# Gated delta-rule decoder layer on eight cores: Gram rows spread through device memory, a scan that stays in SBUF, five work banks

## Chip, cores and metric

The program runs once on all 8 cores of one Trainium2 chip. Its time is the device time of the slowest core in microseconds; less is better. Each of four sequences is shared by two cores, and each core gives out 256 of the 512 tokens.

## What is computed

One decoder layer in fp32: a gated delta-rule attention, a linear cross-attention over a context of 1024 rows and a gated feed-forward block. The change touches the first alone. Cut to what matters:

```
q, k, v = silu(causal_conv4(x @ W*))          # 16 heads of 128; k times 128 ** -0.5
a = sigmoid(x @ Wa); beta = sigmoid(x @ Wb)   # a: one decay for each row of the state
for t in range(512):                          # state St: 128 x 128 for each head
    err = St @ k_t - v_t
    St = a_t[:, None] * St - (beta_t * err)[:, None] * k_t[None, :]
    o_t = St @ q_t
```

The decay a differs from channel to channel and the update of one position enters all later ones, so within a stretch of positions the errors e_t are found one after the other. What the error of position t adds to a later position s is e_t times the product of keys k_t . k_s (a row of the Gram matrix, the same number for every channel) times the product of the decays between them (one number for each channel).

## The kernel before

**Tiles and stages.** Channels of the value side lie on the 128 partitions; heads and positions lie along the rows. The sequence is four windows of 128 positions (`NWIN`), a window four groups of 32 (`NG`), a group four chunks of 8 (`NCK`, `CH`): 16 groups, 64 chunks. In windows 0 and 1 only errors are needed (`width` 1); in windows 2 and 3 each key column has a query column beside it (`width` 2) and everything read for a later position is twice as wide. `slab(block, w)` (L512) issues the scan of window w together with the projections, convolutions and gates of window w + 1; slab -1 is a projection alone, and beside the scan of window 3 the context products run instead of a projection. Then comes the token phase (from L1607), which the change leaves alone.

**Order.** Each engine's order is written out: `SLOTS` (L78) lists for a group the slot "enter" and, for each chunk, eight steps and a node; `in_slots` (L550) walks it on every engine and gives each slot its scan work and a number of ticks of the other work (`TICKS`). An engine never overtakes its own order; it waits on semaphores of the others. `GRAM_AT` (L146), `PACK_AT` and `SPREAD_AT` set the slots of the key products. PSUM results of the scan go through a ring of `NWORK` = 3 banks (`bank`, L649): TensorE fills the next one when the one three tiles back is emptied by ScalarE or VectorE.

**One chunk on VectorE.** `start_chunk` (L1367) decays what the earlier state gives and subtracts the values. Then `step` (L1419) runs 7 or 8 times: multiply the decayed Gram row by the error column, the same for all later columns (`tmp`, L1430), and subtract it from the later errors and outputs (`EO`, L1435). The decayed Gram row of the next step, `decayed_gram` (L1400, its instruction is L1411), is a product of the row in PSUM and of the decays in `dec`; it is issued between the two, so no wait falls between them without work, except at the last step. `node` (L1461) ends the chunk: the errors are scaled (`decay_updates`, L1451 to L1458), TensorE transposes them (L832), ScalarE takes them out (L1093, `UTs`), TensorE multiplies them by the products with later chunks (L841), and VectorE takes that off the next chunk (L1479, L1491). At a group's end the same goes through L803 and L1383, and the new group's reading of the state comes through L792 and L1351.

**How a Gram row reaches all partitions.** `make` issues a `gram8` product for each chunk (L757): head and key on the partitions. ScalarE copies it out (`mg8`, L1093), GpSimd masks the blocks of other heads (`mask`, L1242), and `spread` (L807) multiplies, step by step, a matrix `sel8` of ones and zeros by the masked rows; every partition of the PSUM tile `gb` (two banks) then holds the row. This is the group L820, some 15 products in fp32 for a chunk of either width, each shown as two instructions.

**Decays in a chunk.** `decays_in_chunk` (L1186, its instruction is L1195) has GpSimd build all products of decays within a chunk by eight dependent multiplications, one chunk at a time, after `gb_free` of the chunk before.

**SyncE.** The queue of SyncE (L578 on) issues the weight loads for the projections, each after `ag_full` of the head two before, the beta rows that go through device memory (`spread_betas`), and in the last slab the output weights, the context and its weights.

## Time and profile before

| what | value |
|---|---|
| median of 3 runs (lowest, highest) | 1334.11 us (1321.96, 1340.36) |
| the profiled execution, its own time | 1324.27 us |
| its span on the slowest core (2 of 0 to 7) | 1322.6 us |
| spans of the eight cores | 1309.9 to 1322.6 us |
| granted TensorE clock, mean of die 0 and of die 1 | 0.834 and 0.848 |
| TensorE matmul busy | 1076.9 us, 81% |
| TensorE weight load busy (overlaps) | 946.3 us, 72% |
| VectorE busy | 858.4 us, 65% |
| ScalarE busy | 334.4 us, 25% |
| GpSimd busy | 544.6 us, 41% |
| bytes moved by DMA | 101.12 MB |

The span is cut here into the start (0 to 95 us), the scans of windows 0 and 1 (95 to 340, 340 to 585), of windows 2 and 3 (585 to 900, 900 to 1180), and the token phase. A busy share close to one would tell of an engine that is never waited for by anything but itself; here no engine comes to that, and what counts is who waits for whom. Columns of a stretch read: its bounds, its length, then for each engine busy us and instructions, then the granted clock as a share of full speed.

### The profile page before, as it was taken

To read this page: it belongs to the slowest core of one execution; us is meant where nothing else is said; L and a number is where in the kernel's file an instruction comes from. 1 tells how busy PE (TensorE), PEld (TensorE's weight loads), DVE (VectorE), ACT (ScalarE), POOL (GpSimd) and SP (SyncE) were. 2 spreads that over 40 slices of the span, in tenths; PEclk is the share of its full clock that TensorE was granted. 3 is DMA by queue.
4 is the path that set the end of the run, shared out by engine and by line. 5 is a ranking of instruction groups with operands and counts; after the bars stand their busy time and mean duration, and the time that the engine had idled before them with its cause. 6 is when DMAs were issued, how large, how long until landed. Compare 5 with 4: busy or idle time off the path is not lost. (4 is left out here: it accounts for less than half of the span.)

```text
span 1322.6 us, 19181 instructions; the slowest of 8 cores (1309.9 to 1322.6 us)
## 1 busy us (share of the span) xinstructions
PE 1076.9 (81%) x6300; PEld 946.3 (72%) x6300; DVE 858.4 (65%) x2743; ACT 334.4 (25%) x994; POOL 544.6 (41%) x1160
## 2 busy tenths in 40 slices
PE   3767779888798888898877877779879898767898
PEld 3757778778788887787776776667768787635584
DVE  3767688676877867688597787754566465732321
ACT  2443132322323322223132231112212231202110
POOL 1245456455455645445354244343444434300000
PEclk9988687867888976687698887689988798858899
DMA  5943122131323322032131221032100000036500
GB/s 133 257 125 120 49 72 73 52 116 41 120 80 120 121 80 81 32 120 81 40 120 41 81 80 32 1 105 88 56 9 9 1 0 1 13 114 188 187 0 16
DMA packets 32210, 101.12 MB, mean 76 GB/s; under 512 B 3376, under 2 KB 19952, under 8 KB 26352
## 3 DMA queue, kind: packets, MB, share of 16 engines
q1 hardware_dynamic: 31248, 98.33, 22.8%
q10 hardware_dynamic: 864, 1.57, 0.4%
q8 instruction: 51, 0.84, 0.3%
q14 instruction: 47, 0.39, 0.1%
HBM read 99.34 MB, written 0.56 MB: 76 GB/s over the span
## 5 line engine op out<-in xcount | busy, mean ns | idle before, releaser
L1195 POOL TENSOR_TENSOR dec<-dec,A 128x16 f32<-128x16 f32 (+7 forms) x512 | 192.9, 377 | 35.1
L1307 DVE SCALAR_TENSOR_TENSOR z<-ybuf,chan_s,z 128x128 f32<-128x128 f32 x480 | 186.5, 436 | 23.7 <-ACT carry L980 22.4
L1242 POOL TENSOR_TENSOR mg<-mg,mask 128x128 f32<-128x128 f32 (+1 forms) x64 | 36.5, 570 | 393.3 <-ACT mg L1093 393.3
L1430 DVE TENSOR_TENSOR tmp<-DG,EO 128x240 f32<-128x240 f32 (+7 forms) x480 | 160.7, 335 | 25.2 <-DVE EO L1435 0.9
L694 PE MATMUL qkvb<-xnT,wt 128*128 128x128 f32 (+1 forms) x1088 | 165.7, 309 | 12.1 <-DMA wt<-in_wall 10.7
L820 PE MATMUL gb<-mg,sel 128*128 128x240 f32 (+7 forms) x960 | 168.5, 325 | 7.6 <-DVE DG L1411 5.3
L820 PEld LDWEIGHTS gb<-mg,sel 128*128 128x128 f32 x960 | 161.5, 230 | 18.3 <-issue 7.6
L1435 DVE TENSOR_TENSOR EO<-EO,tmp 128x240 f32<-128x240 f32 (+7 forms) x480 | 166.4, 347 | 2.2
L694 PEld LDWEIGHTS qkvb<-xnT,wt 128*128 128x128 f32 x1088 | 153.9, 221 | 17.3 <-DMA wt<-in_wall 11.3
L1411 DVE TENSOR_TENSOR DG<-gb,dec 128x256 f32<-128x256 f32 (+7 forms) x480 | 124.1, 259 | 17.2 <-PE gb L820 16.9
L694 PE MATMUL ag<-xnT,wt 128*128 128x128 f32 x672 | 102.4, 306 | 0.0
L694 PEld LDWEIGHTS ag<-xnT,wt 128*128 128x128 f32 x672 | 94.4, 218 | 2.4 <-issue 1.1
L1242 POOL TENSOR_TENSOR mL<-mL,mask 128x128 f32<-128x128 f32 (+2 forms) x71 | 55.4, 783 | 77.5 <-ACT mL L1093 77.5
L832 PE MATMUL work<-ident,u 128*128 128x128 f32 x64 | 19.7, 351 | 79.9 <-DVE u L1451 75.2
L792 PEld LDWEIGHTS work<-kbq,Sk 128*128 128x128 f32 x480 | 82.7, 272 | 0.0
L792 PE MATMUL work<-kbq,Sk 128*128 128x64 f32 (+1 forms) x480 | 82.5, 348 | 0.0
L858 PE MATMUL work<-Kn,UT 32*128 32x128 f32 x448 | 76.9, 320 | 0.0
L1093 ACT ACTIVATE mg<-work 128x128 f32<-128x128 f32 (+1 forms) x64 | 21.0, 329 | 213.7 <-PE work L757 213.7
L832 PEld LDWEIGHTS work<-ident,u 128*128 128x128 f32 x64 | 9.3, 158 | 88.3 <-DVE u L1451 71.6
L858 PEld LDWEIGHTS work<-Kn,UT 32*128 32x128 f32 x448 | 64.9, 219 | 9.6 <-issue 5.5
L757 PE MATMUL work<-kbq,kC 128*128 128x128 f32 (+1 forms) x192 | 59.5, 399 | 7.7 <-POOL U L1145 2.4
L1479 DVE TENSOR_TENSOR tmp<-work,dec 128x128 f32<-128x128 f32 (+1 forms) x48 | 17.1, 357 | 73.8 <-PE work L841 73.8
(226 smaller groups left out, 1882.3 us busy)
## 6 DMA issues: line engine op xcount, KB each, us to landing
wt<-in_wall SPq DMA_DIRECT2D x32, 1280.0 KB, 6.8
wt<-in_wall SPq DMA_DIRECT2D x24, 768.0 KB, 6.0
Wgu<-in_wgu SPq DMA_DIRECT2D x2, 2816.0 KB, 26.8
bbc<-beta_rows SPq DMA_DIRECT2D x4, 1024.0 KB, 5.9
EO<-in_wall SPq DMA_DIRECT2D x4, 768.0 KB, 8.9
OG<-in_wall SPq DMA_DIRECT2D x4, 768.0 KB, 10.5
G<-in_wo SPq DMA_DIRECT2D x12, 256.0 KB, 2.6
W<-in_w SPq DMA_DIRECT2D x3, 1024.0 KB, 12.1
```

The source lines that it names most:

```text
L694: last = mm(out, wbufs[h % NBUF][:, k, wgt, :], xnT[:, k, first:], start=(k == 0), stop=(k == KT - 1))
L757: last = mm(out[:, i * P * qw:(i + 1) * P * qw], keys[:, i * n:(i + 1) * n, :], view(kbq, of_group(G) * 2 + (i * n * TS + t_to) * qw, [TS ...
L792: last = mm(out[:, o * qw * TS:(o + 1) * qw * TS], Sk[:, h % 4, h // 4, :], view(kbq, of_group(G) * 2 + h * TS * qw, [1, TS * qw]), start= ...
L820: last = mm(view(gb, (n % 2) * COLS + at, [1, NH * wd]), view(sel8, t, [0, P]), view(mg8, (N % 2) * 256 + s, [qw * CH, NH], [1, wd]), star ...
L832: last = nc.tensor.transpose(out[:, i * P:(i + 1) * P], src, ident[:])
L858: last = mm(out[:, i * DK:(i + 1) * DK], UT32[rows, i, :], Kn[rows, i, :], start=True, stop=True)
L1195: ins = nc.gpsimd.tensor_tensor(row(t, 1, m), row(t + 1, 0, m), view(A, of_group(G) + ck * CH + t + 1, [TS, NH], [0, m]), ALU.mult)
L1242: nc.gpsimd.tensor_tensor(dst, dst, own, ALU.mult).then_inc(masked, 1)
L1307: ins = nc.vector.scalar_tensor_tensor(zj, ybuf[:, s, j, tap:tap + P], chan_s[:, h, j * TAPS + tap:j * TAPS + tap + 1], zj, ALU.mult, ALU.add)
L1411: ins = tt(view(DG, t % 2 * NH * 2 * CH, *dims(QW * m)), view(gb, n % 2 * COLS + at, *dims(wd)), view(dec, ck % 2 * NH * DECAYS + DECAY_AT ...
L1430: mark = chain.mark(tt(tm, view(DG, t % 2 * NH * 2 * CH, [pitch, NH], [1, wd]), view(EO, e0, [QW * TS, NH], [0, wd]), ALU.mult))
L1435: ins = tt(rest, rest, tm, ALU.subtract)
```

## The change

- **Gram products.** `gram8` goes; `diag` takes its place: all four chunks of a group at once at step 1 of chunk 2 of the group before (`DIAG_AT`), the same products, but stored with the keys of eight positions for all heads on the partitions. ScalarE copies 128x512 (one or two per group) to `stage`; no mask follows.
- **Rows through device memory.** SyncE stores `stage` to `raw_rows` (`rows_to_memory`), waits for it, gathers with 7 or 8 DMAs from device memory to device memory the runs on the block diagonal (`pack_rows`), and at each node loads a chunk's packed rows to all 128 partitions (`spread_rows`, two slots `gs`): 560 columns at width 1, 1152 at width 2. SyncE now walks the same slots as the other engines; its weight loads stand at ticks, and waits for VectorE (`ec_final`) stand between them.
- **Decaying the rows.** GpSimd multiplies a chunk's rows in place by the decay products, one instruction for a chunk (`decayed_rows`, at step 5 of the chunk before). `spread`, `sel8`, `gb`, `decayed_gram` and `DG` go. `step` keeps its two instructions with a wait between them.
- **Decay products** are made for two chunks at a time (`decays_of_half`): eight multiplications of twice the columns for two chunks; those from the chunk's start stand in `F`.
- **Banks.** The two PSUM banks of `gb` go to the ring: `NWORK` = 5.
- Before the first scan, slab -1 ends with `diag` 0, its copy, the store, the gather and two spreads.

```diff
-GRAM_AT = {("step", 0, 1): ("gram8", 0, 1), ("step", 1, 0): ("gram8", 0, 2), ("step", 1, 3): ("gramL16", 0, 0),
-           ("step", 1, 5): ("gramL8", 0, 2), ("step", 2, 0): ("gram8", 0, 3),
-           ("step", 3, 1): ("gram8", 1, 0), ("step", 3, 5): ("gramL8", 1, 0)}
-PACK_AT = ("step", 2, 3)
-SPREAD_AT = 3
+GRAM_AT = {("step", 1, 3): ("gramL16", 0, 0), ("step", 1, 5): ("gramL8", 0, 2), ("step", 3, 5): ("gramL8", 1, 0)}
+PACK_AT = ("step", 2, 0)
+DIAG_AT = ("step", 2, 1)
+ROWS_OUT_AT, ROWS_PACKED_AT = ("step", 2, 2), ("step", 2, 3)
+DECAYS_AT, DG_AT = 2, 5
+NSLOT = 2
...
-NWORK = 3
+NWORK = 5
...
+                def rows_to_memory(G):
+
+                    sp.wait_ge(work_by["A"], ring.count(("diag", G, groups_width(G) - 1)))
+                    qw = groups_width(G)
+                    n = qw * COLS
+                    sp.dma_start(raw_rows[:, 0:n + qw], stage[:, 0:n + qw]).then_inc(rows_out, 16)
+
+                def pack_rows(G):
+
+                    sp.wait_ge(rows_out, 16 * (G + 1))
...
+                    for t in range(steps_of(qw)):
+                        m = ROW(t) * qw
+                        src = bass.AP(raw_rows.tensor, t * pitch + t * qw + 1, [[P * qw, NCK], [CH * (pitch + qw), NH], [1, m]])
+                        dst = bass.AP(packed_rows.tensor, G % 2 * NCK * 2 * ROWS + qw * ROW_AT[t], [[2 * ROWS, NCK], [m, NH], [1, m]])
+                        sp.dma_start(dst, src).then_inc(rows_packed, 16)
+
+                def spread_rows(N):
+
+                    G, ck = divmod(N, NCK)
...
+                    if ck == 0:
+                        sp.wait_ge(rows_packed, 16 * rows_before(G + 1))
+                    if N >= NSLOT:
+                        sp.wait_ge(ec_final, N - NSLOT + 1)
+                    sp.dma_start(gs[:, N % NSLOT, 0:n], packed_rows[G % 2, ck, 0:n].partition_broadcast(P)).then_inc(rows_in[N % NSLOT], 16)
...
+                    if slot == ROWS_OUT_AT and G + 1 < NGT:
+                        rows_to_memory(G + 1)
+                    if slot == ROWS_PACKED_AT and G + 1 < NGT:
+                        pack_rows(G + 1)
+                    if slot[0] == "node" and N + NSLOT < NGT * NCK:
+                        spread_rows(N + NSLOT)
...
+                def decays_of_half(half):
+
+                    G, j = divmod(half, NCK // 2)
+                    if half >= 2:
+
+                        pool.wait_ge(node_ready, 2 * half - 2)
+                    if half:
+                        pool.wait_ge(dg_ready, 2 * half)
+                    a = lambda t, m: view(A, of_group(G) + j * 2 * CH + t, [CH, 2], [TS, NH], [0, m])
+                    row = lambda t, i, m: view(D, ROW_AT[t] + i, [ROWS, 2], [ROW(t), NH], [1, m])
+                    for t in range(CH - 2, -1, -1):
+                        mul(row(t, 1, ROW(t) - 1), row(t + 1, 0, ROW(t) - 1), a(t + 1, ROW(t) - 1))
...
+                def decayed_rows(N):
+
+                    qw = groups_width(N // NCK)
+                    pool.wait_ge(rows_in[N % NSLOT], 16 * (N // NSLOT + 1))
+                    n = ROW_AT[steps_of(qw)]
+                    g = view(gs, N % NSLOT * 2 * ROWS, [qw, n], [1, qw])
+                    nc.gpsimd.tensor_tensor(g, g, view(D, N % 2 * ROWS, [1, n], [0, qw]), ALU.mult).then_inc(dg_ready, 1)
...
-                    mark = chain.mark(tt(tm, view(DG, t % 2 * NH * 2 * CH, [pitch, NH], [1, wd]), view(EO, e0, [QW * TS, NH], [0, wd]), ALU.mult))
-                    if t + 1 < GSTEPS:
-                        decayed_gram(g, ck, t + 1)
-                    dve.wait_ge(dve_chain, mark)
+                    chain.link(tt(tm, view(gs, N % NSLOT * 2 * ROWS + QW * ROW_AT[t], [QW * ROW(t), NH], [1, wd]),
+                                  view(EO, e0, [QW * TS, NH], [0, wd]), ALU.mult))
```

## Rows read from the trace of the kernel before

**Rows 1.** Busy time by stretch: the scans of windows 0, 1, 2, 3.

```profile
95.00:340.00 245.00, 200.97 (x1305) 188.67 (x1306) 179.43 (x664) 67.79 (x220) 134.41 (x306) 0.79 0.24 78
340.00:585.00 245.00, 211.56 (x1386) 197.27 (x1385) 188.26 (x652) 74.05 (x237) 124.22 (x280) 0.80 0.25 91
585.00:900.00 315.00, 254.42 (x1442) 225.46 (x1441) 235.92 (x705) 76.29 (x216) 140.50 (x287) 0.79 0.19 66
900.00:1180.00 280.00, 233.78 (x1275) 199.78 (x1273) 164.96 (x492) 59.89 (x144) 112.66 (x196) 0.85 0.11 33
sum 1085.00, PE 900.74 PEld 811.19 DVE 768.56 ACT 278.02 POOL 511.80; mean PE 225.18 PEld 202.80 DVE 192.14 ACT 69.50 POOL 127.95
```

**Rows 2.** Waits of VectorE, 95 to 1180 us: total us, times, longest.

```profile
DVE tmp L1479 <- PE work L841: 73.8, 41, 9.6
DVE oc L1514 <- PE work L887: 59.6, 8, 9.8
DVE EO L1351 <- PE work L792: 49.0, 18, 6.7
```

**Rows 3.** Waits of TensorE in the same stretch, the longest.

```profile
PE work L832 <- DVE u L1451: 75.2, 24, 7.1
```

**Rows 4.** VectorE in order of time, window 2: start us, us, instruction.

```profile
694.46 0.42 DVE L1479 TENSOR_TENSOR tmp<-work,dec 128x256 f32<-128x256 f32 x1 [1.18 <-PE work L841]
...
695.45 0.41 DVE L1430 TENSOR_TENSOR tmp<-DG,EO 128x240 f32<-128x240 f32 x1
695.77 0.38 DVE L1411 TENSOR_TENSOR DG<-gb,dec 128x224 f32<-128x224 f32 x1
696.07 0.40 DVE L1435 TENSOR_TENSOR EO<-EO,tmp 128x240 f32<-128x240 f32 x1
...
706.80 0.20 DVE L1430 TENSOR_TENSOR tmp<-DG,EO 128x48 f32<-128x48 f32 x1
...
707.03 0.32 DVE L1435 TENSOR_TENSOR EO<-EO,tmp 128x48 f32<-128x48 f32 x1
...
708.88 0.17 DVE L1430 TENSOR_TENSOR tmp<-DG,EO 128x16 f32<-128x16 f32 x1
709.09 1.03 DVE L1435 TENSOR_TENSOR EO<-EO,tmp 128x16 f32<-128x16 f32 x1
```

**Rows 5.** Costliest groups of the page: busy us, mean ns, idle before.

```profile
L1195 POOL TENSOR_TENSOR dec<-dec,A 128x16 f32<-128x16 f32 (+7 forms) x512 | 192.9, 377 | 35.1
L1242 POOL TENSOR_TENSOR mg<-mg,mask 128x128 f32<-128x128 f32 (+1 forms) x64 | 36.5, 570 | 393.3 <-ACT mg L1093 393.3
...
L820 PE MATMUL gb<-mg,sel 128*128 128x240 f32 (+7 forms) x960 | 168.5, 325 | 7.6 <-DVE DG L1411 5.3
...
L1411 DVE TENSOR_TENSOR DG<-gb,dec 128x256 f32<-128x256 f32 (+7 forms) x480 | 124.1, 259 | 17.2 <-PE gb L820 16.9
```

**Rows 6.** Two stretches at one granted clock each.

```profile
248.00:257.00 9.00, 9.00 (x43) 9.00 (x44) 5.51 (x26) 0.28 (x1) 1.65 (x6) 0.50 0.06 20
...
312.00:356.00 44.00, 38.99 (x326) 36.92 (x325) 37.35 (x131) 16.63 (x56) 26.99 (x63) 1.00 0.31 109
```

**Rows 7.** GpSimd in order of time, beside the last of rows 4.

```profile
709.03 1.04 POOL L1242 TENSOR_TENSOR mL<-mL,mask 128x512 f32<-128x512 f32 x1 [0.76 <-ACT mL L1093]
```

**Rows 8.** Instructions on the tile tmp: ns least, median, most; times; forms.

```profile
L1435 DVE TENSOR_TENSOR EO<-EO,tmp x480: 185/299/1189, 101.0 to 1166.8; 128x112 f32<-128x112 f32 x22, 128x16 f32<-128x16 f32 x22, 128x80 f32<-128x80 f32 x22, 128x48 f32<-128x48 f32 x20
```

**Rows 9.** GpSimd by form: busy us, mean ns, idle before.

```profile
L1242 POOL TENSOR_TENSOR mL<-mL,mask 128x512 f32<-128x512 f32 x31 | 33.2, 1070 | 21.5 <-ACT mL L1093 21.5
...
L1208 POOL TENSOR_TENSOR kbq<-kbq,mask_s 128x1024 f32<-128x1024 f32 x8 | 15.4, 1928 | 8.4 <-ACT kbq L1029 8.4
```

**Rows 10.** A DMA issue of the page: KB each, us to landing.

```profile
bbc<-beta_rows SPq DMA_DIRECT2D x4, 1024.0 KB, 5.9
```

**Rows 11.** VectorE at the start of the scan.

```profile
100.65 0.27 DVE L1430 TENSOR_TENSOR tmp<-DG,EO 128x112 f32<-128x112 f32 x1
...
105.31 0.61 DVE L1307 SCALAR_TENSOR_TENSOR z<-ybuf,chan_s,z 128x128 f32<-128x128 f32 x2 [4.03 <-ACT carry L980]
```

279 lines of the change are left out of this document (134 added, 145 removed).

## The prediction

> **What bounds the kernel now.** I read the busy time by stretch first, then the waits, then single steps in order of time. In the four scans, 1085 us long, TensorE is busy 900.7 us and VectorE 768.6 us [rows 1]. Neither is full. Each waits for the other in turn: VectorE's longest idle times all end on a TensorE product [rows 2], and TensorE's on VectorE's scaled errors, 75.2 us [rows 3]. Even where TensorE stood ready, VectorE is idle 1.18 us at a node, the way through transpose, copy and product [rows 4]. So two orders interlock: their busy times add up to 1669.3 us in 1085 us, 1.5385 us of work for each us. My sum supposes that this degree of overlap stays, and asks what the change makes of either busy time. GpSimd, with 511.8 us, bounds nothing by itself; what it does to VectorE is the heart of the matter.
>
> **TensorE.** The 960 instructions that spread the rows go, 168.5 us [rows 5]. The diag products are the gram8 products in another slot. Of 5408 instructions in the scans [rows 1] 4448 stay. How long they take hangs on the granted clock: 38.99 / 326 = 0.120 us each in a stretch at full clock (2.4 GHz), 9.00 / 43 = 0.209 us in one at 0.50 (1.2 GHz) [rows 6]. The mean of the scans, 900.7 / 5408 = 0.167 us, is what one gets with 0.52 of the instructions at the lower level. At that share the rest takes 741 us. I take a share of 0.62, because the fall to 0.50 follows gaps of an engine that was nearly full before, and a sixth less work in it makes more gaps: 0.175 x 4448 = 779 us. Ends: 0.52, and 1.
>
> The Trainium skill, "TensorE: Matmul & The Clock Gate", Part 1, says that the default state is the throttled one and that activity releases it. That speaks against taking work from TensorE; the trace has both levels in the scans, and what the rule would make of the whole is a rival below.
>
> **VectorE, what goes.** The 480 decayed Gram rows are 124.1 us of busy time [rows 5], but little of it is on VectorE's way, since each runs in the shadow of its neighbour. At 240 columns the multiplication starts at 695.45 and ends at 695.86, and the subtraction starts at 696.07. Without the row between them it starts after a link, 0.04 us as from 709.05 to 709.09, at 695.90: 0.17 us won. At 48 columns it would start at 707.04 and does start at 707.03: nothing won [rows 4]. In a straight line between, a chunk of width 2 wins 0.6 us and one of width 1 (112 columns and fewer) 0.15 us, 32 of each 24 us; I put 25. The 64 first rows of a chunk go whole, 64 x 0.26 = 17 us, though most lie ahead of a wait for TensorE.
>
> **VectorE, what comes: GpSimd's hold.** At 709.09 the subtraction on 128x16 takes 1.03 us, while the least of its group is 0.185 us; a GpSimd product of 128x512 ran from 709.03 to 710.07 [rows 4, 7, 8]. VectorE, with both inputs in SBUF, stood until it ended: 0.84 us lost to an instruction of 1.04 us, 0.8 of it. Both instructions of `step` are of this kind. The decayed Gram row, with one input in PSUM, is not, and it leaves. The new `decayed_rows` is a long one, at step 5, in the midst of the steps. GpSimd takes 1070 ns for 512 columns and 1928 ns for 1024 [rows 9], 1.68 ns a column, so 1.15 us for 560 and 2.14 us for 1152: 32 x 3.29 = 105 us. At 0.8 VectorE loses 84 us. Ends: nothing, if it falls into idle time, and 105. The 64 masks of mg go, 36.5 us [rows 5]; as short ones they hold less, I take 11 us (ends 0 and 36). The decay chain goes from 512 instructions, 192.9 us [rows 5], to 256 of 144 columns on average. On the line through those two forms [rows 9] one is 0.45 us, 115 us in all: half as many, each a little longer. I put no change on VectorE (ends -20 and +15). GpSimd's total stays: -192.9 + 115 - 36.5 + 105.
>
> The Trainium skill, "SBUF — State Buffer", Who interferes with whom, has the pair of ports as an exclusive lock for the whole instruction against a VectorE instruction with two SBUF inputs. By that rule alone the cost would be the 105 us in full and the sum some 14 us longer; the 0.84 of 1.04 us is what the trace shows.
>
> VectorE: 768.6 - 25 - 17 - 11 + 84 = 800 us. It becomes the busier engine.
>
> **Waits and queues.** Three DMAs in a row stand between diag and the rows in `gs`: store, gather (7 or 8 issues), spread. They are issued from step 2 of chunk 2 for a group that starts some fourteen slots later, at 15 to 19 us for nine slots (245 / 16 and 315 / 16 [rows 1]) more than 20 us. The nearest row is the beta rows, 1024 KB to all partitions, landing 5.9 us after issue [rows 10]; a chunk's 287 or 590 KB needs less. Hidden, then; if not, the price is a wait at each group. SyncE's waits for `ec_final` and for the store stand ahead of its weight loads. TensorE itself can't pass the node before VectorE gets there, so a load comes late by one landing at most: 0, ends 0 and 16 x 3 us. ScalarE trades 64 copies for 24 wider ones and is 278.0 us busy [rows 1]: 0. The start is bare: diag, copy, store, gather, spread and GpSimd's 1.15 us, at 2 to 4 us for each landing, put the first step from 100.65 to about 110. VectorE waited until 105.31 for the next projection anyway [rows 11], so +5 us (ends 0 and 12). Two more banks free TensorE of waits for an emptied one. No row prices them; TensorE's idle time of 184 us less 75.2 [rows 3] is the upper end, 0 the lower, and I take -5, as no such wait is among the long ones.
>
> **Sum.** (779 + 800) / 1.5385 = 1026 us for the scans instead of 1085: -59, +5, -5. The profiled execution's own time is 1324.3 us (span 1322.6), so 1265. The median of the three runs is 1334.1, 10 us over that execution: 1275 us.
>
> **Rivals**, all as median:
>
> 1. *The clock stays* (share 0.52). For it: with the scan shorter, TensorE's work per us falls less than its work. (741 + 800) / 1.5385 = 1002: 1250 us. With GpSimd's hold at half, 42 us, too: 1222. Chance of this side 0.22.
> 2. *The clock takes the gain back.* The stretch at the half clock holds the engine at 9.00 of 9.00 us [rows 6], so work is slow just where it is on the way. At a share of 0.8: 0.191 x 4448 = 851 us, (851 + 800) / 1.5385 = 1073: 1322 us, no change to be seen. At 1: 931 us, 1125: 1375 us. The page named above points this way. Against it: the full-clock stretch had 5 us of its 44 idle and stood [rows 6]. Chance 0.20 for a share about 0.8.
> 3. *GpSimd becomes the bound, and it is slower.* Its hold counts in full (105 us, VectorE 821 us), the clock falls as in 2, and at a group's start `decayed_rows` comes after the decay chain of the new half (8 x 0.45), two masks of 1.07 us and its own 2.14 us. VectorE's first step waits about its length, 16 x 2.2 = 35 us. (851 + 821) / 1.5385 = 1087: 1324.3 + 2 + 35 = 1361, 1371 us as median. It decides from where VectorE loses more than TensorE wins: GpSimd's hold over 84 us together with a share over 0.8. Against it: GpSimd was idle half the time, and 393.3 us of that went to the mg copies [rows 5], which go. Chance 0.11, the share of 1 in rival 2 counted in.
> 4. *The rows come late*, so the change does not keep the scan in SBUF unhindered: 16 waits of 3 us or weight loads as late, 1275 + 48 = 1323. Chance 0.04.
>
> **Numbers.** Forecast 0.43, with 1250 to 1307 as its own range. What a measurement of this kernel can tell from no change is 2%, 27 us: faster is under 1307, slower over 1361. Faster: 0.43 + 0.22 = 0.65. Within: 0.20 + 0.04 = 0.24. Slower: 0.11. The range is 1215 (rival 1 with half the hold) to 1345 (rival 2 with a late start and some waits of rival 4); it leaves out rival 3 and a little below. With every end at its best, (741 + 716) / 1.5385 = 947, the median would be about 1195.
>
> **What would show it.** TensorE: no L820 group, some 780 us busy in the scans, mean granted clock down by a few hundredths from the 0.79 to 0.85 of now [rows 1]; unchanged or higher is rival 1. VectorE: no wait for `dg_ready`; about 800 us busy; multiplications and subtractions beside `decayed_rows` with 1 to 2 us each, and that group near 105 us on GpSimd. The long waits of VectorE [rows 2] shorter by a third; if they keep their length, TensorE's relief fell where nothing waited for it. SyncE's weight loads still landing before their product. I would be wrong above all in the constant overlap: if VectorE's idle time at the nodes is mostly the fixed way through three engines, as the 1.18 us, less of TensorE's relief arrives and the time goes toward 1310.

## The result, and the profile after

The changed kernel takes 1342.2 us (median of 20 runs, 1335.25 to 1366.9), the kernel before 1334.6 us over 20 runs. The ratio is 1.0082, 95% interval 1.0052 to 1.0113: a little slower, and no change by the 2% bound. The forecast was 1275. The medians are of all runs; the ratios compare undisturbed runs alone, and the text goes by them. Where I turn a difference of ratios into microseconds, I multiply it by 1334.6.

The page of the changed kernel, core 7, span 1336.9 us (own time 1339.03): the line of busy times, then groups (busy us, mean ns, idle before):

```profile
PE 992.0 (74%) x5340; PEld 856.9 (64%) x5340; DVE 861.8 (64%) x2264; ACT 329.2 (25%) x954; POOL 563.3 (42%) x887
...
L1357 DVE SCALAR_TENSOR_TENSOR z<-ybuf,chan_s,z 128x128 f32<-128x128 f32 x480 | 198.9, 462 | 17.4 <-ACT carry L1011 16.3
L1463 DVE TENSOR_TENSOR tmp<-gs,EO 128x240 f32<-128x240 f32 (+7 forms) x480 | 180.6, 376 | 36.1 <-POOL gs L1243 25.8
L1466 DVE TENSOR_TENSOR EO<-EO,tmp 128x240 f32<-128x240 f32 (+7 forms) x480 | 173.6, 362 | 16.5
...
L1243 POOL TENSOR_TENSOR gs<-gs,D 128x560 f32<-128x560 f32 (+1 forms) x64 | 121.6, 1901 | 47.2 <-DMA gs<-packed_rows 47.2
L1168 POOL TENSOR_TENSOR D<-D,A 128x32 f32<-128x32 f32 (+6 forms) x224 | 103.3, 461 | 16.2
```

Over the whole span TensorE went from 1076.9 to 992.0 us and VectorE from 858.4 to 861.8 (core 2 before, core 7 after). The spread products and the decayed Gram rows of [rows 5] are gone. (The spread products are 7 or 8 for a chunk, 480 in all, and stand in the trace as 960 instructions, 15 for a chunk on the mean; it is instructions that are counted from here on.) VectorE has 479 instructions fewer and is busy as long. GpSimd's new product is 121.6 us where 105 were forecast.

Busy time of core 7 by the same stretches as [rows 1] (PE, PEld, DVE, ACT, POOL with counts, granted clock, DMA share, GB/s):

```profile
95.00:340.00 245.00, 168.47 (x982) 155.05 (x980) 175.76 (x511) 63.11 (x197) 130.08 (x229) 0.73 0.38 100
340.00:585.00 245.00, 188.45 (x1179) 174.06 (x1179) 186.06 (x532) 71.92 (x227) 125.00 (x217) 0.78 0.42 121
585.00:900.00 315.00, 233.59 (x1185) 204.16 (x1186) 242.22 (x593) 77.46 (x213) 153.33 (x225) 0.70 0.40 105
900.00:1180.00 280.00, 214.52 (x1064) 179.89 (x1063) 162.53 (x381) 58.47 (x138) 122.89 (x139) 0.79 0.24 64
sum 1085.00, PE 805.03 PEld 713.16 DVE 766.58 ACT 270.97 POOL 531.30; mean PE 201.26 PEld 178.29 DVE 191.64 ACT 67.74 POOL 132.83
```

The granted clock fell in every stretch, by 0.02 to 0.09. The two engines together now do 1572 us in 1085, 1.449 for each us; before it was 1.5385. The prediction had 779 + 800 = 1579 us of work for the two, and 1579 / 1.449 = 1090 us where it said 1026: nearly the whole miss is in that one number. That the sum of the work came out so near was luck, as two errors cancelled: TensorE is 26 us above its forecast in these stretches, VectorE 33 us under it. The waits of the changed kernel, 95 to 1180 us, say where (us in total, times, longest), to be laid beside [rows 2, 3]:

```profile
PE work L877 <- DVE u L1482: 129.1, 27, 20.5
...
DVE tmp L1505 <- PE work L886: 99.9, 44, 28.8
...
POOL gs L1243 <- DMA gs<-packed_rows: 47.2, 8, 18.9
...
DVE EO L1401 <- PE work L838: 37.1, 15, 5.8
...
DVE oc L1540 <- PE work L931: 33.3, 6, 13.0
...
DVE tmp L1463 <- POOL gs L1243: 25.8, 2, 19.5
```

TensorE waits 129 us for VectorE's scaled errors (75 before), and VectorE 100 us for the product behind them (74 before). Both longest waits grew, in a kernel with less work on TensorE and as much on VectorE. The wait for the output's product shrank (59.6 to 33.3), and so did the one for the new group's reading of the state (49.0 to 37.1).

**A split that the sums don't show.** VectorE's order is 64 runs of steps, from a chunk's first multiplication to its last subtraction, with a node between two. I added both up in the traces, as means of the eight cores. Idle is VectorE's, in brackets; us:

```
kernel                        ratio    steps (idle)   nodes (idle)
before                        1        704 (155)      358 (144)
changed                       1.0082   662 (105)      392 (176)
short_rows                    0.9512   605 (104)      374 (173)
dve_rows                      0.9517   610 ( 95)      370 (115)
split_rows                    0.9940   646 ( 99)      385 (174)
ring3                         1.0080   648 ( 98)      399 (187)
ring3_spread                  1.0283   649 (108)      426 (217)
sp_order                      0.9977   663 (103)      380 (166)
start_free                    0.9997   665 (108)      394 (180)
combo                         0.9526   610 ( 94)      365 (111)
combo_spread                  0.9739   615 (103)      389 (138)
combo_start                   0.9501   613 ( 98)      364 (108)
before_few_spread             0.9869   694 (145)      351 (137)
before_long_pool              1.0346   722 (150)      387 (146)
before_no_dg                  0.9945   684 (163)      378 (180)
before_no_dg_few              0.9818   680 (159)      366 (169)
before_free_banks             0.9884   674 (155)      378 (178)
before_free_masks             0.9917   674 (155)      378 (177)
before_no_gram8               0.9636   623 (133)      390 (195)
before_all_gone               0.9401   622 (122)      364 (172)
```

The change made the steps 42 us shorter and the nodes 34 us longer. The start of the scan, outside both, came 20 us later (mean of the cores: 100 us, then 120).

The same time parted another way, again as means of the eight cores, from the first step to the last. Own length is what VectorE's instructions take by the median of their form where GpSimd stands still; lengthened is what those that run beside a GpSimd instruction take above it; the rest is idle. In us:

```
kernel                own length   lengthened   idle
before                615          148          298
changed               562          210          281
short_rows            562          139          278
dve_rows              620          150          211
before_long_pool      617          197          296
before_no_dg          569          150          343
before_free_masks     564          155          333
before_no_gram8       564          120          328
before_all_gone       563          128          295
```

The change took 54 us off VectorE's own length and put 62 us on by GpSimd. This is why it is busy as long with 479 instructions fewer.

### The profile page after: what moved, and what is told of

It reads as the page before. It is cut to its first block and busy times, and to the rows that moved or that the text cites. A ratio compares the mean times of both kernels' runs of the same rounds, so it can differ in the third digit from the quotient of the medians.

```text
span 1336.9 us, 16111 instructions; the slowest of 8 cores (1322.3 to 1336.9 us)
## 1 busy us (share of the span) xinstructions
PE 992.0 (74%) x5340; PEld 856.9 (64%) x5340; DVE 861.8 (64%) x2264; ACT 329.2 (25%) x954; POOL 563.3 (42%) x887
## 5 line engine op out<-in xcount | busy, mean ns | idle before, releaser
L1463 DVE TENSOR_TENSOR tmp<-gs,EO 128x240 f32<-128x240 f32 (+7 forms) x480 | 180.6, 376 | 36.1 <-POOL gs L1243 25.8
L740 PEld LDWEIGHTS qkvb<-xnT,wt 128*128 128x128 f32 x1088 | 169.6, 240 | 27.2 <-issue 16.8
L1243 POOL TENSOR_TENSOR gs<-gs,D 128x560 f32<-128x560 f32 (+1 forms) x64 | 121.6, 1901 | 47.2 <-DMA gs<-packed_rows 47.2
L1168 POOL TENSOR_TENSOR D<-D,A 128x32 f32<-128x32 f32 (+6 forms) x224 | 103.3, 461 | 16.2
L1295 POOL TENSOR_TENSOR ST<-ST,RR 128x512 f32<-128x512 f32 x56 | 59.7, 1083 | 76.1 <-PE work L824 76.1
L1505 DVE TENSOR_TENSOR tmp<-work,F 128x128 f32<-128x128 f32 (+1 forms) x48 | 17.1, 357 | 99.9 <-PE work L886 99.9
L886 PE MATMUL work<-mL,UTs 128*128 128x128 f32 (+1 forms) x128 | 48.1, 495 | 26.0 <-ACT UTs L1129 15.2
L1177 POOL TENSOR_TENSOR z<-z,sg 128x128 f32<-128x128 f32 x64 | 31.3, 489 | 83.9 <-ACT sg L1026 63.2
L1026 ACT ACTIVATE sg<-z 128x256 f32<-128x256 f32 (+1 forms) x64 | 29.9, 467 | 144.7 <-DVE z L1357 144.7
L1129 ACT ACTIVATE mL<-work 128x128 f32<-128x128 f32 (+2 forms) x71 | 32.3, 456 | 123.7 <-PE work L814 71.9
```

Of the source, the lines that this page charges most:

```text
L740: last = mm(out, wbufs[h % NBUF][:, k, wgt, :], xnT[:, k, first:], start=(k == 0), stop=(k == KT - 1))
L886: last = mm(out[:, i * P * QW:(i + 1) * P * QW], UTs[:, i, :], later, start=True, stop=True)
L1168: mul = lambda out, x0, x1: chain.link(nc.gpsimd.tensor_tensor(out, x0, x1, ALU.mult))
L1243: nc.gpsimd.tensor_tensor(g, g, view(D, N % 2 * ROWS, [1, n], [0, qw]), ALU.mult).then_inc(dg_ready, 1)
L1295: nc.gpsimd.tensor_tensor(s, s, view(RR, (G % 2 * NH + p0) * (NCK + 1) + NCK, [NCK + 1, n], [0, DK]), ALU.mult).then_inc(state_decayed, 1)
L1463: chain.link(tt(tm, view(gs, N % NSLOT * 2 * ROWS + QW * ROW_AT[t], [QW * ROW(t), NH], [1, wd]), view(EO, e0, [QW * TS, NH], [0, wd]), ALU ...
```

## The experiments

**1. The hold of GpSimd's long product.** Three kernels: the changed one with the product cut to 16 columns (the rows stay undecayed), the changed one with it moved to VectorE, and the kernel before with a product of as many columns added that nobody waits for.

```diff
 # short_rows, in GpSimd's decayed_rows
-                    n = ROW_AT[steps_of(qw)]
+                    n = 16
 # dve_rows: decayed_rows leaves GpSimd; VectorE, in a node, behind its work for TensorE
+                    r = view(gs, N % NSLOT * 2 * ROWS, [qw, n], [1, qw])
+                    tt(r, r, view(D, N % 2 * ROWS, [1, n], [0, qw]), ALU.mult).then_inc(dg_ready, 1)
 # before_long_pool, at step 5
+                        n = 1152 if groups_width((G * NCK + slot[1] + 1) // NCK) == 2 else 560
+                        chain.link(nc.gpsimd.tensor_tensor(idle[:, 0:n], idle[:, 0:n], idle[:, 0:n], ALU.mult))
```

> The kernel after, with GpSimd's decayed_rows cut to 16 columns of a chunk's rows (the rest of the rows stays undecayed, so the values differ); waits and order are the same. In the kernel after the group is 121.6 us of GpSimd and covers 64.9 us of lengthened VectorE instructions. Theory A, GpSimd's hold on VectorE eats what TensorE's relief brings: 45 to 65 us under the kernel after, ratio to the kernel before 0.96 to 0.975. Theory B, the relief is worth nothing because TensorE's clock falls and its work fell where nobody waited: VectorE's own work still gets shorter, but the time goes down by half of it at most, 15 to 30 us, ratio 0.985 to 1.0. Theory C, three places where rows or weights come late make the loss: the same three remain (start +20, windows 2 and 3 +18 us), the hold is worth 15 to 30 us.

> The kernel after, with the rows of a chunk decayed by VectorE at the node before it, ahead of its wait for TensorE's product, instead of by GpSimd. By the old rows of VectorE (259 ns at the mean, 416 ns for 256 columns) some 0.75 us for 560 columns and 1.4 us for 1152, 68 us in all, laid where VectorE waited 1.0 to 2 us at a node. Theory A: the hold of 122 us of GpSimd goes, about half of the 68 us is hidden, 30 to 60 us under the kernel after, ratio 0.96 to 0.985. Rival, the hold was not the cause: VectorE just has 68 us more, 0 to 30 us over the kernel after, ratio 1.008 to 1.03.

> The kernel before, with one more GpSimd product at step 5 of each chunk: 560 or 1152 columns in place on a tile that nothing else reads or writes, for the next chunk's width. VectorE waits for none of it. Theory A, VectorE is held by such a product while it runs and its order is the path: 60 to 85 us slower than before, ratio 1.045 to 1.065. Rival: what short_rows won came from GpSimd being late with rows and masks, not from the hold; then 10 to 25 us slower, ratio 1.01 to 1.02, with VectorE's busy time nearly unchanged.

Measured: short_rows 1264.7 us, 0.9512 (0.9482 to 0.9541), 76 us under the changed kernel. dve_rows 1268.5 us, 0.9517 (0.9434 to 0.96). before_long_pool 1380.3 us, 1.0346 (1.0265 to 1.0427), 46 us over the kernel before: less than the theory's low end, far over the rival's. The rival also had VectorE's busy time unchanged. It rose by 50 us between the first and the last step, and by 49 of them through lengthened instructions, while the idle time stayed (298 and 296). Likewise the 76 us of short_rows are 71 us less of lengthening and 4 us less idle. So the hold is real on both kernels, and on the changed one it costs more than I had allowed.

How a hold looks: the changed kernel, core 0, in order of time (start us, us, instruction).

```profile
990.23 2.39 POOL L1243 TENSOR_TENSOR gs<-gs,D 128x1152 f32<-128x1152 f32 x1
990.44 2.28 DVE L1463 TENSOR_TENSOR tmp<-gs,EO 128x80 f32<-128x80 f32 x1
992.76 0.24 DVE L1466 TENSOR_TENSOR EO<-EO,tmp 128x80 f32<-128x80 f32 x1
```

A multiplication of 80 columns takes 2.28 us and ends 0.10 us behind GpSimd's product; its neighbour, of the same size, takes 0.24. The page of dve_rows, core 5, shows what is gained by moving the product:

```profile
PE 965.6 (76%) x5340; PEld 834.7 (66%) x5340; DVE 864.0 (68%) x2328; ACT 327.3 (26%) x954; POOL 458.4 (36%) x823
...
L1460 DVE TENSOR_TENSOR tmp<-gs,EO 128x240 f32<-128x240 f32 (+7 forms) x480 | 161.7, 337 | 10.4
...
L1447 DVE TENSOR_TENSOR gs<-gs,D 128x560 f32<-128x560 f32 (+1 forms) x64 | 70.9, 1108 | 30.8 <-DMA gs<-packed_rows 30.8
```

VectorE is busy 864.0 us, as long as in the changed kernel (861.8), and the kernel is 75 us shorter by the ratios. Not how much VectorE does counts, but when. In the steps the lost time came through in full, in both kernels. In the node 71 us of extra products fit into idle time: 115 us idle there against 173 in short_rows, at nearly the same length (370 and 374).

**2. Short products in place of one long one.** The product of the changed kernel in pieces of 144 decays, 288 elements where a group is two wide.

```diff
-                    nc.gpsimd.tensor_tensor(g, g, view(D, N % 2 * ROWS, [1, n], [0, qw]), ALU.mult).then_inc(dg_ready, 1)
+                    for at in range(0, n, 144):
+                        m = min(144, n - at)
+                        g = view(gs, N % NSLOT * 2 * ROWS + at * qw, [qw, m], [1, qw])
+                        product = nc.gpsimd.tensor_tensor(g, g, view(D, N % 2 * ROWS + at, [1, m], [0, qw]), ALU.mult)
+                    product.then_inc(dg_ready, 1)
```

> The changed kernel, with GpSimd's row product cut into pieces of 144 columns (72 for 144 pairs of one head: 4 to 8 short products of some 0.3 to 0.5 us in place of one of 1.1 to 2.4 us). Theory G (VectorE is held only while one GpSimd instruction runs and gets in between two, so short products harm it less): 1290 to 1325 us, ratio 0.97 to 0.993. Theory D (what counts is the sum of GpSimd's busy time beside VectorE, which gets only a little longer by the cuts): no gain, ratio 1.00 to 1.02.

Measured: 1319.0 us, 0.994 (0.9913 to 0.9966), 19 us under the changed kernel. That lies inside theory G's range in microseconds and just outside it by the ratio, with 0.993 inside the interval, and outside D's, which allowed no gain. GpSimd, by form, core 6:

```profile
L1245 POOL TENSOR_TENSOR gs<-gs,D 128x288 f32<-128x288 f32 x128 | 94.6, 769 | 10.7 <-DMA gs<-packed_rows 10.7
L1245 POOL TENSOR_TENSOR gs<-gs,D 128x144 f32<-128x144 f32 x96 | 46.7, 513 | 37.6 <-DMA gs<-packed_rows 37.6
```

All pieces take 155 us where the long ones took 121.6, so the sum rose by over a quarter and the kernel still won. As theory G has it, VectorE gets in between two products, but this gives back only a quarter of the 76 us.

**3. What TensorE's relief is worth.** ring3 has three work banks again, ring3_spread also the 960 instructions of TensorE's spread products, into two banks that nobody reads; before_few_spread keeps 256 of the 960 in the kernel before.

```diff
 # ring3
-NWORK = 5
+NWORK = 3
 # ring3_spread adds, where the kernel before had them
+                        mm(view(gb, f % 2 * COLS + at, [1, NH * wd]), view(ident, t, [0, P]),
+                           view(chan_s, first, [16, NH], [1, wd]), start=True, stop=True)
 # before_few_spread
-                    for t in FILLS[qw][f]:
+                    for t in FILLS[qw][f][-1:]:
```

before_few_spread leaves out 704 of the 960 instructions, and VectorE reads what stands in the bank.

> The kernel after with a ring of three work banks instead of five. All theories: the long waits of TensorE end on VectorE's errors and not on an emptied bank, so 0 to 10 us over the kernel after, ratio to before 1.008 to 1.016. It is the base for ring3_spread.

> ring3 with the 960 instructions of the old spread products put back into TensorE's order at their old places, writing two PSUM banks that nobody reads. Theory A: TensorE's relief is real and is merely offset; taking it back costs 40 to 80 us over ring3. Theory B: 0 to 20 us over ring3, and the granted clock comes back from about 0.78 to 0.83. Theory C: as A.

> The kernel before with one spread product per fill of gb instead of all (the other columns keep what stood there, so the values differ): 256 of 960 instructions stay; everything else, waits included, is as before. It is TensorE's relief alone, with no long GpSimd product and no rows through device memory. Theory A and C: 50 to 90 us faster than before, ratio 0.93 to 0.96. Theory B: ratio 0.98 to 1.0, the granted clock down to about 0.78 as in the kernel after.

Measured: ring3 1.008 (1.0026 to 1.0135), so the two banks are worth nothing measurable. ring3_spread 1.0283 (1.0259 to 1.0308): putting the products back costs 27 us and lifts the granted clock to about 0.83, from 0.79. before_few_spread 0.9869 (0.9846 to 0.9893), 17 us for 704 of 960. Theory A's 40 to 80 and 50 to 90 us fail. In ring3_spread the products lengthen the nodes by 27 us and the steps by 1, and the like pairs of sections 5 and 6 have 24 and 26 in the nodes, 5 and 1 in the steps. So in these pairs TensorE's products beside the steps are nearly all hidden. before_few_spread does not fit so well: 10 us come off the steps and 7 off the nodes.

**4. SyncE's order and the start.** sp_order spreads the gathers over four steps, loads the next group's first rows before the group and puts the output weights first. start_free takes the first two chunks' rows from another tensor, long loaded.

```diff
 # sp_order
-ROWS_OUT_AT, ROWS_PACKED_AT = ("step", 2, 2), ("step", 2, 3)
+ROWS_OUT_AT = ("step", 2, 2)
+ROWS_PACKED_AT = {("step", 2, 4 + i): range(2 * i, 2 * i + 2) for i in range(4)}
+FIRST_ROWS_AT = ("step", 3, 2)
 # start_free, in the first window
+                        sp.dma_start(gs[:, N, 0:n], bass.AP(x.tensor, 0, [[0, P], [1, n]])).then_inc(rows_in[N], 16)
```

> The kernel after, with the gathers of a group issued two at a slot from step 4 of chunk 2 on instead of all at step 3, the first rows of the next group loaded at step 2 of chunk 3, and the output weights of window 3 loaded ahead of store and gather. Theory C: the first group of window 3 loses the 12 us it had gained on the kernel before and some of the 6 us at window 2's go, 8 to 18 us under the kernel after, ratio 0.994 to 1.002. Rival: those groups are late for another reason (rows that land behind the context loads); 0 to 4 us.

> The kernel after, with the rows of the first two chunks loaded at the very start from the input x instead of from the gathered rows (so their values differ): the store and gather of group 0 stay, but VectorE's first step doesn't wait for them. Theory C: the first group is 20 us shorter on the mean of the cores, back to the length it has in the kernel before, and the whole 15 to 22 us, ratio 0.99 to 0.997. Rival: what was idle at the start had been used by TensorE for later work and is lost again in group 1; then 5 us or less, ratio 1.004 or more.

Measured: sp_order 0.9977 (0.994 to 1.0014), 14 us under the changed kernel, as expected; group 12, the first of window 3, counted from the last subtraction of the group ahead to its own last, was 12.7 us longer in the changed kernel than before, and is 0.7 us longer now. Group 8, the first of window 2, was 5.8 us longer and still is 4.6. start_free 0.9997 (0.9951 to 1.0042), 11 us under, less than the 15 expected at least: the first step stands at 100.8 us again, but 10 of the 20 us are lost within group 0, which neither the theory nor its rival had. Both places in the changed kernel, core 0 (a start of a queued row is its issue):

```profile
100.15 0.32 SPq L588 DMA_DIRECT2D raw_rows<-stage  x1
...
103.23 4.42 SPq L599 DMA_DIRECT2D packed_rows<-raw_rows  x7
...
113.53 0.80 SPq L610 DMA_DIRECT2D gs<-packed_rows  x2
...
119.90 1.36 POOL L1243 TENSOR_TENSOR gs<-gs,D 128x560 f32<-128x560 f32 x1 [22.60 <-DMA gs<-packed_rows]
...
121.29 0.46 DVE L1463 TENSOR_TENSOR tmp<-gs,EO 128x112 f32<-128x112 f32 x1 [23.24 <-POOL gs L1243]
...
937.35 4.84 SPq L599 DMA_DIRECT2D packed_rows<-raw_rows  x8
...
942.23 0.46 SPq L639 DMA_DIRECT2D xnT<-in_wo  x1
...
949.61 2.08 PE L946 MATMUL yacc<-G,OG 128*128 128x512 f32 x2 [13.83 <-DMA xnT<-in_wo]
```

At the start the store takes 3.1 us, the seven gathers 10.3 (4.4 of issuing and 5.9 to the landing), the spread 6.4. The first step falls to 121.3 us where [rows 11] have 100.65 on core 2. At 937 eight gathers of 4.8 us stand ahead of the output weights, and TensorE stands 13.8 us.

**5. Both mends together, and TensorE's work on top.** combo is dve_rows with sp_order; combo_spread adds ring3_spread's edit; combo_start gives three of the first seven gathers to ScalarE's queue.

```diff
 # combo_start, ScalarE, first window
+                    for t in range(1, steps_of(1), 2):
...
+                        nc.scalar.dma_start(dst, src).then_inc(rows_packed, 16)
```

> VectorE decays the rows itself at the node before they are read, and SyncE's order is mended (the gathers two to a step, the first rows of the next group behind step 2 of chunk 3, the output weights ahead of the store). Alone the two gave 0.9517 and 0.9977 of the time before, against 1.008 for the change: 74 us and 14 us under it. Theory D (the GpSimd product's hold, and SyncE's order at the entries of windows 2 and 3, are two separate costs): the gains add, 1334 times 0.942, 1253 to 1262 us; group 12, still 9.5 us longer than before with VectorE's decay alone, comes under before's. Theory E (the late group entries are hidden once the nodes wait otherwise, or the hold caused both): 1266 to 1272 us, ratio 0.950 to 0.953.

> The same, with three work banks, and with TensorE still doing the 960 spread products into two banks that nobody reads. It asks what TensorE's relief is worth once GpSimd's long product is gone. With that product in place the same edit cost 30 us. Theory D (VectorE sets the path at most nodes, TensorE at some, whatever GpSimd does): 25 to 40 us over the kernel without them. Theory F (the relief was worth little only because VectorE, lengthened by GpSimd, was the path): with VectorE relieved TensorE is more of the path, so 45 to 80 us over.

> The first kernel of this set, with the seven gathers of the first group split between two queues, four from SyncE and three from ScalarE's. The seven took 4.4 us to issue from SyncE alone, so theory D expects the first step 1.5 to 2.5 us earlier and the total 0 to 3 us under the first kernel of this set, inside the scatter of the runs; if issue is not what lasts there but the transfers are, the first step does not move.

Measured: combo 1259.1 us, 0.9526 (0.9497 to 0.9555); by the ratio no gain over dve_rows, by the median 9 us. Group 12 came down by 7.7 us, so the late weights were real, but theories D and E stay undecided in the total. combo_spread 0.9739 (0.9638 to 0.9839), 28 us more, as D: TensorE's relief has the same price with GpSimd's product gone, F fails. combo_start 1257.3 us, 0.9501 (0.9437 to 0.9564), the lowest median here, and not to be told from combo. On core 0 the gathers take 1.5 us less to issue and the first step stands at 118.64 instead of 118.68. On the mean of the cores it stands at 116.6 instead of 117.7, 1.1 us earlier where 1.5 to 2.5 were expected, while the cores of one kernel differ by 6 to 8 us. How much of the start is issue and how much is landing, this pair does not settle.

**6. Where the rest of the gain is.** The parts of the kernel before, taken away one behind the other: VectorE's decayed Gram rows (before_no_dg, and with few spreads before_no_dg_few), TensorE's and GpSimd's waits for the banks (before_free_banks), the wait for the mask (before_free_masks), the 64 Gram blocks of eight steps (before_no_gram8), and the spreads (before_all_gone).

```diff
 # before_no_dg
+                    if t != fills[f][-1]:
+                        return
 # before_free_banks: VectorE reads no bank, so TensorE doesn't wait for one
-                    if n >= 2:
-                        pe.wait_ge(gb_free, n - 1)
 # before_no_gram8
-GRAM_AT = {("step", 0, 1): ("gram8", 0, 1), ("step", 1, 0): ("gram8", 0, 2), ("step", 1, 3): ("gramL16", 0, 0),
-           ("step", 1, 5): ("gramL8", 0, 2), ("step", 2, 0): ("gram8", 0, 3),
-           ("step", 3, 1): ("gram8", 1, 0), ("step", 3, 5): ("gramL8", 1, 0)}
+GRAM_AT = {("step", 1, 3): ("gramL16", 0, 0), ("step", 1, 5): ("gramL8", 0, 2), ("step", 3, 5): ("gramL8", 1, 0)}
```

> The kernel before, without VectorE's decayed Gram rows: of the 480 products only the last of each filled bank stays, on one column per head, to give the bank back; the steps read a tile of zeros. TensorE and GpSimd do all they did. In the kernel before, VectorE's 64 runs of steps (first multiplication to last subtraction) take 704 us and the stretches between them, the nodes, 358 us; in the changed kernel 662 and 392. Theory H (steps and TensorE's work overlap: what shortens the steps hides less of TensorE's work, and part comes back as waiting at the nodes): steps 640 to 665 us, nodes 370 to 395 us, 20 to 40 us under the kernel before, ratio 0.970 to 0.985. Rival K (the nodes keep their length): steps the same, nodes 350 to 362 us, ratio 0.955 to 0.967.

> The same, and TensorE keeps only 256 of its 960 spread products, the edit that alone took 17 us off the kernel before. Theory H: with short steps TensorE is later at the nodes, so the relief is worth more, 25 to 45 us on top of the first kernel of this set, nearly all of it at the nodes. Rival K (TensorE's relief has one price whatever the steps take): 10 to 20 us on top.

> The kernel before, without any of VectorE's decayed Gram rows, and TensorE therefore spreads its 960 rows without waiting until VectorE gives a bank back. Inside VectorE's steps the kernel before stands idle 158 us, the changed one 113; 102 and 64 us of that end on two products of TensorE (the output's and the errors' ones). The same with the rows cut, but the banks still given back, left 166 us. Theory L (TensorE stood behind the returned banks, and those two products with it): idle in the steps 115 to 135 us, 25 to 50 us under the kernel with the rows cut, ratio to before 0.96 to 0.975. Rival M (it is the time of the spread products, or their masked copies, that holds them): idle 155 to 170 us, ratio 0.985 to 0.995.

> The same, and the spread products read two tiles that are always ready in place of the masked copy of the Gram block, so TensorE doesn't wait for GpSimd's mask either. Theory L: no more than 5 us under the first kernel of this set. Theory N (the mask, which waits for ScalarE's copy and GpSimd, held TensorE): idle in the steps falls only here, to 115 to 135 us, 25 to 50 us under the first kernel.

> The kernel before without VectorE's decayed Gram rows and with TensorE's 960 spread products in two banks that nobody reads, as in the last set, and now also without the 64 Gram blocks of eight steps: their products in the ring of three work banks, ScalarE's 64 copies out of it and GpSimd's 64 masks go. (Where the decays were read from the tile that they fill, a tile of zeros is read.) The last set left VectorE idle 156 us inside its steps, 54 of them at the output's product and 49 at the errors' one; the changed kernel has 31 and 33. Theory O (TensorE stood behind ScalarE's emptying of those blocks in the ring, and the two products behind it): idle in the steps 105 to 130 us, 25 to 50 us under the last set, ratio 0.95 to 0.972. Rival P (something else in the order): 150 to 160 us, ratio 0.985 to 0.992.

> The same, and without the 960 spread products too: all that the change removes from TensorE, ScalarE and VectorE is gone, and nothing of the way through memory is added. If the relief of TensorE is worth 30 us as in the changed kernel and its relatives, 22 to 38 us under the first of this set. The changed kernel with its row product cut to 16 columns took 1265 us: the whole removal should come to 1240 to 1275 us, whichever way the first kernel goes; over 1285 us would mean that the change won by something else too.

Measured, as ratio and step from the kernel ahead of it: before_no_dg 0.9945 (0.991 to 0.9981), -7 us. The nodes are 20 us longer, as theory H had it and K did not, but the steps only 20 us shorter where 39 to 64 were expected: all of it is given back. before_no_dg_few 0.9818 (0.9771 to 0.9865), -17 us from before_no_dg, as much as the same edit gave by itself, so K holds for TensorE's price. before_free_banks 0.9884 (0.9842 to 0.9926), -8 us, with the idle time in the steps at 155 us: theory L fails, M holds. before_free_masks 0.9917 (0.9887 to 0.9946): no gain, N fails. before_no_gram8 0.9636 (0.9532 to 0.974), -37 us: this was the missing part. The time is theory O's, the place is not: the idle time in the steps falls by 22 us only, to 133 where it said 130 at most, and 18 us of idle time come back in the nodes. before_all_gone 0.9401 (0.9314 to 0.9487), -31 us, 1252.1 us, as expected.

The longest waits of VectorE in before_free_masks, core 2, and in before_no_gram8, core 2:

```profile
DVE tmp L1466 <- PE work L837: 85.4, 43, 13.0
DVE oc L1501 <- PE work L883: 58.9, 8, 9.3
DVE tmp L1376 <- PE work L804: 58.6, 15, 9.9
DVE EO L1344 <- PE work L793: 49.3, 20, 7.0
```

```profile
DVE tmp L1462 <- PE work L835: 89.9, 45, 13.7
DVE tmp L1372 <- PE work L802: 68.8, 15, 9.7
DVE EO L1340 <- PE work L791: 49.3, 18, 7.0
DVE oc L1497 <- PE work L881: 43.6, 8, 10.1
```

Only the output's product (oc) comes sooner. What changed most is VectorE's busy time: 34 us less from the first step to the last, 29 of them in the steps. Its own length is the same (564 us in both), the lengthening beside GpSimd falls from 155 to 120, and the idle time in all hardly moves (333 and 328). So the gain has the size of a smaller hold by GpSimd, which has 64 masks fewer, 36 us of work; 13 us of the lengthening lay beside the masks themselves. No run took the masks away and left the blocks in the ring and ScalarE's copies, so the shares are not shown.

## Why the prediction was wrong

The measured time lies in the range, the direction does not: 1275 was forecast, with 0.65 for faster by over 2%. By its own steps:

**The constant overlap failed, and with it TensorE's term.** "My sum supposes that this degree of overlap stays", says the prediction, and names it as the step most likely to be wrong, but with the time going toward 1310; it went past that. The overlap fell from 1.5385 to 1.449. The sum priced TensorE's relief at 122 / 1.5385 = 79 us. Three pairs price the 960 instructions at 27, 28 and 31 us (ring3, combo and before_no_gram8 against the same with or without them), and two price 704 of them at 17. TensorE's busy time fell by 85 us on the pages, not 122, as the clock fell further: 805.03 / 4410 = 0.183 us an instruction is, on the prediction's own line from 0.120 to 0.209, a share of 0.70 at the lower level (0.66 on core 0, 796.04 us for 4444), where 0.62 was taken. The rest of the miss is the place. In the three pairs the products beside VectorE's steps are nearly all hidden, and what they cost is waited for at the nodes. On the other side the hold, which the sum divided by the same 1.5385, came through in full. Two engines that take turns gave no common rate of overlap that a sum can divide by.

**The clock** fell as the prediction said, by "a few hundredths", from 0.834 and 0.848 (medians of the two dies) to 0.786 and 0.779. What that took back no run separates, but rival 2 is not the cause of the result: before_all_gone runs at 0.79 and is 6% faster than the kernel before.

**GpSimd's hold** was named in kind and mis-sized. The product was 121.6 us long (forecast 105; 2414 ns for 1152 columns where the line gave 2.14 us), and the forecast charged 84 us of busy time, divided by 1.5385, so 55 us. It cost 76. In the traces VectorE's instructions beside these products are 81 us longer than the same forms where GpSimd stands still (mean of the eight cores), 60 of them in the steps; the 65 us that I named ahead of short_rows was too low. Against short_rows VectorE is busy 56 us more in the steps (557 against 500), where nothing divides it, and 15 us more in the nodes. The Trainium skill, "SBUF — State Buffer", Who interferes with whom, calls the shared pair of ports an exclusive lock, over which a VectorE instruction contends with GpSimd's reads when both its inputs are in SBUF, and not when at most one is. The instance of 2.28 us beside 2.39 agrees, and so do the decayed Gram rows beside the product added in before_long_pool (below).

**Rival 3** had the right mechanism, the hold in full length, and the wrong price: 1371 us. Its second half, the first step of each group waiting for GpSimd, did not come. On core 7 VectorE waited twice for `dg_ready`, 25.8 us, 19.5 of it at the start.

**VectorE's other terms.** The forecast was +31 us of busy time, measured +3.4 on the pages. The decayed Gram rows and first rows were given 42 us, 27 of the total by the divisor. Taken away alone the decayed rows take 45 us off VectorE's busy time and give 7, for its idle time grows by the same 45 (298 to 343): the nodes grow by what the steps lose. Why time taken off the steps gives nothing there, and time put on them by before_long_pool costs its full length in the same kernel, is open; that the two orders are about in balance would fit both, but it was not tested. The masks of mg were given 11, 7 of the total. With the Gram blocks that they belong to they were worth 33 to 37, the largest gain of the change, and the prediction treated those blocks only as products "in another slot". TensorE's place in the ring, ScalarE's copies and GpSimd's masks went together. VectorE's wait for the output's product in the steps got 18 us shorter by it (54 to 36), but other waits took that up; what is left in the balance is the 35 us by which GpSimd lengthens VectorE less.

**Waits and queues.** Start: +5 us (end 12); the first step came 20 us later and start_free gives 11 us back. I had taken 2 to 4 us for each landing; on core 0 the second and third take 5.9 and 6.4, and the seven gathers 4.4 us of issues on top. SyncE's order: 0 was taken, with "a load comes late by one landing at most" and 16 x 3 us as the end. The runs put it at 14 us, within that end, but nearly all in one group instead of sixteen: the first of window 3, 12 us shorter by the mend; the first of window 2 gained 1.2 of its 5.8.

**Two more banks**: -5 taken, nothing measured.

**The sum as measured.** All that is removed: -80 us (before_all_gone), where the terms gave (122 + 25 + 17 + 11) / 1.5385 = 114. What is added: 76 for the hold and, between short_rows and before_all_gone, 15 for start, queues and the rest, together 91, where 55 + 5 were given. -80 + 91 = +11, and the measured difference of the ratios is 0.0082 x 1334.6 = 11 us. This closes by construction, except that the 15 us lie under the 25 that start_free and sp_order give when added: they overlap.

That a product of as many columns costs 46 us in the kernel before and 76 in the changed one has three reasons in the traces, whose shares are not shown. The added one is shorter, 103 us in all against 121 (2.12 us against 2.40 for 1152 columns, means of the cores). Less of it lies beside VectorE's steps, 40 us against 65. And the decayed Gram row, with one input in PSUM, runs on beside it. before_long_pool, core 3:

```profile
718.24 2.14 POOL L1268 TENSOR_TENSOR idle<-idle 128x1152 f32<-128x1152 f32 x1
718.33 0.25 DVE L1416 TENSOR_TENSOR DG<-gb,dec 128x96 f32<-128x96 f32 x1
718.50 2.00 DVE L1440 TENSOR_TENSOR EO<-EO,tmp 128x112 f32<-128x112 f32 x1
```

On the eight cores 66 decayed Gram rows began with over 0.5 us of the added product still to run; none took over 0.42 us, as without GpSimd. Of the multiplications and subtractions of the steps 138 began so, and none took under 0.83 us.

## What to carry to other kernels

Before summing busy times, split the path at the hand-overs and ask of each microsecond on which side it lies: here work beside the other engine's run was nearly all hidden, and time added to the run of the engine that leads cost its full length. Time taken off that run need not come back: in before_no_dg 45 us of busy time gave 7. Put no long GpSimd product of two SBUF operands beside a chain of short VectorE ones; the same product on VectorE, in a place where it waits anyway, took 1.1 us instead of 1.9 and won 75 us. Part VectorE's busy time into its own length and what GpSimd adds to it: the two moved by 54 and 62 us here, in opposite directions, and the total hid both. Price a group of small helper products with its copies, masks and buffer slots as one, and try its removal by itself before adding the machinery that replaces it.

## What the hardware showed that I had not expected

- An elementwise product of two SBUF tiles took GpSimd 2414 ns for 1152 columns and VectorE 1430 ns, and 1387 against 787 ns for 560. By form, the changed kernel on core 7, then dve_rows on core 5:

```profile
L1243 POOL TENSOR_TENSOR gs<-gs,D 128x1152 f32<-128x1152 f32 x32 | 77.2, 2414 | 22.5 <-DMA gs<-packed_rows 22.5
L1243 POOL TENSOR_TENSOR gs<-gs,D 128x560 f32<-128x560 f32 x32 | 44.4, 1387 | 24.6 <-DMA gs<-packed_rows 24.6
```

```profile
L1447 DVE TENSOR_TENSOR gs<-gs,D 128x1152 f32<-128x1152 f32 x32 | 45.7, 1430 | 6.9 <-DMA gs<-packed_rows 6.9
L1447 DVE TENSOR_TENSOR gs<-gs,D 128x560 f32<-128x560 f32 x32 | 25.2, 787 | 23.9 <-DMA gs<-packed_rows 23.9
```

- A VectorE instruction with one input in PSUM ran on beside a long GpSimd product (0.42 us at most), one with both in SBUF stood until it ended (0.83 us at least).
- Spreading 280 KB over all partitions took 4.8 us to land and 576 KB took 4.6: here the size did not matter.
- Three small DMAs in a row through device memory took 20 us from the first issue to the use of the data.
